# Rows of B and C for two chunks in one transfer, a semaphore for the masks, softplus correction beside the logarithm, and a new order of all slots

**Trace summary.** The page is one execution under the profiler, slowest core; times in us unless marked ns, Lnnn a source line. Parts: engine busy times, 40 slices in busy tenths (PEclk is TensorE's granted clock), DMA queues, the critical chain, the costliest instruction groups (busy, mean ns, idle before and its releaser), DMA issues.

```text
span 542.8 us, 7384 instructions; the slowest of 8 cores (531.2 to 542.8 us)
## 1 busy us (share of the span) xinstructions
PE 425.5 (78%) x2456; PEld 275.7 (51%) x2456; DVE 382.1 (70%) x896; ACT 289.9 (53%) x576; POOL 157.7 (29%) x91
## 2 busy tenths in 40 slices
PE   2778978778778888899996538576867879999983
PEld 1234655455535566798862113122322456888872
DVE  6797735456745722455675799799998875888884
ACT  6214554555543465635356575445554143989883
POOL 5004000103300001010202345998978200132235
PEclk9897999899989999999997566689978976999998
DMA  5062800030005000000006062876862000000001
GB/s 132 3 177 44 241 12 0 2 60 1 1 2 136 1 1 2 1 1 2 1 1 140 26 154 58 166 214 147 172 118 56 2 0 0 2 0 2 1 1 39
DMA packets 19012, 28.70 MB, mean 53 GB/s; under 512 B 1736, under 2 KB 9184, under 8 KB 18848
## 3 DMA queue, kind: packets, MB, share of 16 engines
q1 hardware_dynamic: 18976, 28.25, 22.6%
HBM read 24.31 MB, written 0.66 MB: 46 GB/s over the span
## 4 chain that ended last, share of the span: by engine, by line
PE 40%; DVE 19%; ACT 15%; issue 13%; POOL 10%; DMA 3%; POOLq 0%; SPq 0%; DVEq 0%; ACTq 0%
POOL sb_stack L1765 6%; DVE sb_mx L1030 4%; PE ps_wide L690 3%; PE ps_am L708 3%; PE ps_wide L619 2%; ACT sb_stack L1632 2%; PE ps_bb L793 2%; PE ps_am L793 2%; ACT sb_tmp L1510 2%; ACT sb_stack L1648 2%; PE ps_wide L857 2%; POOL sb_stack L1777 2%; PE ps_wide L692 2%; PE ps_wide L836 2%; DVE ps_wide L1212 1%
## 5 line engine op out<-in xcount | busy, mean ns | idle before, releaser
L836 PE MATMUL ps_wide<-sb_stack,sb_first 128*128 128x512 f32 x128 | 75.1, 727 | 32.7 <-DVE sb_stack L1222 26.8
L1765 POOL TENSOR_TENSOR sb_stack<-sb_stack 128x1024 f32<-128x1024 f32 x32 | 74.6, 2351 | 32.0 <-DVE sb_stack L1230 22.6
L836 PEld LDWEIGHTS ps_wide<-sb_stack,sb_first 128*128 128x128 f32 x128 | 26.7, 226 | 78.6 <-DVE sb_stack L1222 44.7
L1510 ACT ACTIVATE sb_tmp<-ps_wide 128x384 f32<-128x384 f32 x92 | 42.9, 490 | 41.3 <-PE ps_wide L694 27.3
L690 PE MATMUL ps_wide<-sb_masks 128*128 128x256 bf16 x128 | 36.7, 287 | 11.6 <-ACT sb_tmp L1510 8.3
L1725 POOL TENSOR_TENSOR sb_turned<-sb_turned,sb_stack 128x512 f32<-128x512 f32 x16 | 23.2, 1447 | 77.7 <-ACT sb_stack L1648 77.7
L1212 DVE TENSOR_TENSOR_SCAN ps_wide<-ps_am,sb_stack 128x512 f32<-128x512 f32 x32 | 38.4, 1216 | 9.1 <-issue 4.4
L1604 ACT ACTIVATE ps_am<-sb_tmp,sb_rest 128x255 f32<-128x255 f32 x64 | 27.4, 464 | 29.2 <-DVE ps_wide L1212 28.7
L1754 POOL TENSOR_TENSOR sb_rstd<-sb_ve,sb_minus_half 128x4 f32<-128x4 f32 (+1 forms) x10 | 13.0, 1299 | 100.0 <-DVE sb_ve L1328 91.0
L1604 ACT ACTIVATE ps_bb<-sb_tmp,sb_rest 128x255 f32<-128x255 f32 x64 | 27.7, 465 | 24.0 <-DVE ps_wide L1212 12.1
L1030 DVE TENSOR_REDUCE sb_mx<-ps_wide 128x2 f32<-128x512 f32 (+1 forms) x48 | 30.8, 682 | 12.9 <-PE ps_wide L667 12.8
(11 more groups left out here) (240 smaller groups left out, 1172.8 us busy)
## 6 DMA issues: line engine op xcount, KB each, us to landing
sb_stack<-bc_scratch SPq DMA_DIRECT2D x32, 256.0 KB, 6.7
sb_res<-bc_scratch SPq DMA_DIRECT2D x16, 256.0 KB, 6.9
sb_tmp<-bc_scratch SPq DMA_DIRECT2D x16, 256.0 KB, 6.5
sb_k_masked<-sb_tmp SPq DMA_DIRECT2D x32, 96.0 KB
sb_gu_raw<-in_gate_up SPq DMA_DIRECT2D x2, 1024.0 KB, 9.0
sb_w_raw<-in_w SPq DMA_DIRECT2D x1, 1024.0 KB, 8.0
sb_attn<-in_attn SPq DMA_DIRECT2D x1, 704.5 KB, 6.8
sb_rest<-in_rest SPq DMA_DIRECT2D x1, 524.5 KB, 5.3
```

The source lines that it names most:

```text
L836: mm(my.wide.buf(("y", chunks[c][0])), ident[:, :], my.hsr.buf(use), start=False, stop=(use[1:] == (NCH - 1, 1)), skip_group_check=True).t ...
L1510: A(my.pr.buf(use), my.wide.buf(use)[:, 0:PROB], ACT.Exp, scale=SCALE).then_inc(my.wide.sem_free(use), 1)
L1765: G(my.dbr.buf(use).rearrange("p (j d t) -> p j d t", j=2, d=ND), my.brow[:, c % ROW_BUFS, :, :].unsqueeze(2).to_broadcast([P, 2, ND, S]), ...
```

**Timings so far.**

| | us |
|---|---|
| median of 3 runs (lowest to highest) | 546.1 (545.0 to 547.74) |
| the profiled execution's own time | 544.82 |
| its span, slowest core | 542.8 |
| TensorE busy | 425.5 (78%) |
| VectorE busy | 382.1 (70%) |
| ScalarE busy | 289.9 (53%) |
| GpSimd busy | 157.7 (29%) |
| row transfers of B, 32 of 256 KB, issue to landing | 6.7 (median) |

**Computes.**

```python
# L0: rotary causal attention (16 heads of 8), no residual
x = attn_ref(x)
# L0 ffn: causal attention and a mixture of 8 experts (top 2), both residual
x = x + attention(layernorm(x))
x = x + moe_mlp(layernorm(x))
# L1: state-space layer
u, z = split(layer_norm(x) @ W_in.T); u = silu(conv4(u) + conv_b)
dt_in, Bm, Cm = split(u @ W_x.T)                 # 8, 16, 16 columns
dt = softplus(dt_in @ W_dt.T + dt_bias)          # (l, 256)
h[l] = exp(dt*A) * h[l-1] + dt * Bm * u          # (256, 16) states
y = (sum_n h[:, n] * Cm[n] + u*D) * silu(z);  x = x + y @ W_out.T
# L1 ffn: 16 clipped gated experts (top 4)
```

**Modification.** The rows of two neighbouring chunks come in one transfer of 512 KB, issued once the two chunks whose buffers they take are done. The masks leave the group of the attention constants: they have a semaphore of their own, and are loaded behind the second pair's x. Two operations of softplus (the rounding error of 1 + e, and x less that error) move from the dt_u slot to the softplus slot, where the logarithm runs on ScalarE. The order of the slots is new on all five engines.

```diff
 MERGE = {
     "vector": (
...
-        "1100110101001110011010100101011001110110101000101010110000110101101111010100010101101101001001010111"
...
+        "1111001011000110011011010010101001110111001000011010110000101101101111010100101011110101010010011011"
...
-        LOAD_ATTN = [(attn[:, :], inp["attn"]), (masks[:, :], inp["masks"])]
+        LOAD_ATTN = [(attn[:, :], inp["attn"])]
+        LOAD_MASKS = [(masks[:, :], inp["masks"])]
...
                 if c >= ROW_BUFS:
-                    sp.wait_ge(*my.dbr.filled(chunks[c - ROW_BUFS]))
-                sp.dma_start(my.brow[:, c % ROW_BUFS, :, :],
-                             my.bc_dram[seq, 2 * g:2 * g + 2, :].unsqueeze(0).to_broadcast([P, 2, S]))\
-                  .then_inc(my.b_in[c % ROW_BUFS].sem, 16)
+                    for two in range(2):
+                        sp.wait_ge(*my.dbr.filled(chunks[c - ROW_BUFS + two]))
+                at = c % ROW_BUFS
+                sp.dma_start(my.brow[:, at:at + 2, :, :].rearrange("p b j t -> p (b j) t"),
+                             my.bc_dram[seq, 2 * g:2 * g + 4, :].unsqueeze(0).to_broadcast([P, 4, S]))\
+                  .then_inc(my.b_in[at // 2].sem, 16)
...
                 if c >= ROW_BUFS:
-                    for j in range(2):
-                        sp.wait_ge(*my.times_done((*chunks[c - ROW_BUFS], j)))
+                    for two in range(2):
+                        for j in range(2):
+                            sp.wait_ge(*my.times_done((*chunks[c - ROW_BUFS + two], j)))
...
             def chunk(my, c, j):
-                if j == 1 and c + ROW_BUFS < len(chunks):
-                    b_rows(my, c + ROW_BUFS)
-                    c_rows(my, c + ROW_BUFS)
+                ahead = c - 1 + ROW_BUFS
+                if (c % 2, j) == (1, 1) and ahead < len(chunks):
+                    b_rows(my, ahead)
+                    c_rows(my, ahead)
...
             for n, my in enumerate(pairs[1:], 1):
                 sp.dma_start(my.xin[:, :, :], x_dram[n]).then_inc(my.x_loaded.sem, 16)
+            load(LOAD_MASKS, masks_loaded)
...
             def max_pass(my, a, s, g):
 
+                if (a, s, g) == (0, 0, 0):
+                    pe.wait_ge(*ATTN_LOADED)
+                    pe.wait_ge(*MASKS_LOADED)
...
             pe.wait_ge(*FIRST_LOADED)
-            pe.wait_ge(*ATTN_LOADED)
...
                 V.tensor_scalar(my.sp_w, my.sp_e, 1.0, None, ALU.add).then_inc(my.spw_ready.sem, 1)
 
-            def softplus(my):
-
                 dve.wait_ge(*my.spw_ready.at(1))
                 my.steps.note(V.scalar_tensor_tensor(out=my.sp_e, in0=my.sp_w, scalar=-1.0, in1=my.sp_e,
                                                   op0=ALU.add, op1=ALU.subtract))
...
                 my.steps.note(V.tensor_tensor(my.sp_x, my.sp_x, my.sp_e, ALU.subtract))
+
+            def softplus(my):
+
+                dve.wait_ge(*my.spl_ready.at(1))
                 dve.wait_ge(*my.steps.now())
-                dve.wait_ge(*my.spl_ready.at(1))
                 V.tensor_tensor(my.dt[:, :, :].rearrange("p d t -> p (d t)"), my.sp_x, my.sp_l, ALU.add)\
                     .then_inc(my.dt_ready.sem, 1)
```

More of the change, by code:

```diff
@@ L197 @@
     "sync": (
[L198 to L201, removed]
+        "0000101110010001000010001000010001111001110011010000000001010100001100111111101011001110110010111010"
+        "1010010101110100011101010001101101101010111100010110110111011000000111110000110111100100100001100011"
@@ L202 @@
+        "0010111111000111100011110111101110100010100100111011001111011100110010101101001110000100001111010100"
+        "01101111001000010000001"
     ),
     "tensor": (
-        "0001011001000010100000101010101010010101001011001000100100101000101010100110111011011011011010101101"
-        "1011010001010101010110101010110100111001010110111000101111000111111001001111001010001111001001011100"
-        "0000011011100111100011000110110001111111010011011101101110010110010101000100000011010001000001011111"
@@ L207 @@
-        "11111110000000000101110"
+        "0100010011000001100000101010110101000101001011010010010001001000101010100111011011011011011010101101"
+        "1110010001010100110101110011010100110101001110110001111001100001110110010001001100101110011001010110"
+        "0011111101101100100110010111101100010111001110010100011011100111111001101000000001101001000001011111"
+        "11100111100000000101101"
     ),
     "vector": (
-        "0001110001000001001000001111001010010101001001000111000011100000101001011101110101111011010010111000"
@@ L211 @@
-        "1100110101001110011010100101011001110110101000101010110000110101101111010100010101101101001001010111"
-        "1010110100101010101010001010111110101010111100101010101111010100101110010100001010101001100000011111"
-        "11111110000000000110101"
+        "0010010101000001010000010111011001010001010110010000100000011010101001101111001110110011101011101000"
+        "1111001011000110011011010010101001110111001000011010110000101101101111010100101011110101010010011011"
+        "0101010101011101001010101111001101010101110101010010101110101010010111000100010010101001100000011111"
@@ L214 @@
+        "11100111100000000110110"
     ),
     "scalar": (
[L216 to L219, removed]
+        "1000001010010100000101100110001010010011001110001100100000011010011010000111010110011110011101100011"
@@ L220 @@
+        "1111100001011000110101110110100011011001110101001100110000011010111010110011101100011001101110100110"
+        "1010010110010110010011111111001110001001110111010010111010100001010110110011000010100010000001011111"
+        "11100111100000000101101"
     ),
     "gpsimd": (
-        "0000000000001011000001001000000001011100110101000011110110110111011101111101011001111011010101010111"
-        "0001110101111000010010100001110110011100101001001101001101100010110100010110111011001011001010001010"
@@ L224 @@
-        "1101101011010101100001011010101110011001011101001011101111100100001001110010100100101110000010011111"
-        "11011111010000000010101"
+        "0000000010010000110011001010010011001001001101001010000001011000011110011010011101110111101101110110"
+        "1111001111110001101010101100011000110110010000000111000111101001101010101010110010011000111101011010"
+        "1010111010011010001001110111111010101101101110100101010100001001000001110101100101110001000001011111"
+        "11010111110000000001101"
@@ L333, in __init__ @@
                      for buf in (res[:, 0:T], res[:, T:2 * T], tmp[:, 2 * T:3 * T], tmp[:, 3 * T:4 * T])]
+        self.crow_pairs = [buf.rearrange("p (j t) -> p j t", j=4) for buf in (res[:, 0:2 * T], tmp[:, 2 * T:4 * T])]
         self.mx, self.recip = sb("mx", [P, NT, HG, 2, 4]), sb("recip", [P, 2, H // 2])
@@ L406, in __init__ @@
         self.dbc_out = signal("dbc_out")
-        self.b_in, self.c_in = ([signal(f"{n}_in{b}") for b in range(ROW_BUFS)] for n in "bc")
+        self.b_in, self.c_in = ([signal(f"{n}_in{b}") for b in range(ROW_BUFS // 2)] for n in "bc")
         self.spa_ready, self.spw_ready, self.spl_ready = signal("spa_ready"), signal("spw_ready"), signal("spl_ready")
@@ L482, in build_program @@
         LOAD_DOWN = [(down[:, :, :], inp["down"].rearrange("e f c -> f e c"))]
-        first_loaded, attn_loaded, experts0_loaded, experts1_loaded, late_loaded, down_loaded = (
-            sem(f"{n}_loaded") for n in ("first", "attn", "experts0", "experts1", "late", "down"))
-        FIRST_LOADED, ATTN_LOADED, EXPERTS0_LOADED, EXPERTS1_LOADED, LATE_LOADED, DOWN_LOADED = (
+        first_loaded, attn_loaded, masks_loaded, experts0_loaded, experts1_loaded, late_loaded, down_loaded = (
+            sem(f"{n}_loaded") for n in ("first", "attn", "masks", "experts0", "experts1", "late", "down"))
+        FIRST_LOADED, ATTN_LOADED, MASKS_LOADED, EXPERTS0_LOADED, EXPERTS1_LOADED, LATE_LOADED, DOWN_LOADED = (
             (s, 16 * len(loads)) for s, loads in
-            ((first_loaded, LOAD_FIRST), (attn_loaded, LOAD_ATTN), (experts0_loaded, LOAD_EXPERTS0),
+            ((first_loaded, LOAD_FIRST), (attn_loaded, LOAD_ATTN), (masks_loaded, LOAD_MASKS), (experts0_loaded, LOAD_EXPERTS0),
              (experts1_loaded, LOAD_EXPERTS1), (late_loaded, LOAD_LATE), (down_loaded, LOAD_DOWN)))
@@ L549, in c_rows @@
                 if c >= ROW_BUFS:
-                    for j in range(2):
-                        sp.wait_ge(*my.times_done((*chunks[c - ROW_BUFS], j)))
-                sp.dma_start(my.crow[c % ROW_BUFS],
-                             my.bc_dram[seq, NS + 2 * g:NS + 2 * g + 2, :].unsqueeze(0).to_broadcast([P, 2, S]))\
-                  .then_inc(my.c_in[c % ROW_BUFS].sem, 16)
+                    for two in range(2):
+                        for j in range(2):
+                            sp.wait_ge(*my.times_done((*chunks[c - ROW_BUFS + two], j)))
+                at = c % ROW_BUFS
+                sp.dma_start(my.crow_pairs[at // 2],
```

(10 more changed lines are left out.)

**Outcome.** New time over old: 0.985, so faster.

The kernel after takes 538.3 us (median of the runs beside 545.9 us before); the ratio is 0.985, with a 95% interval of 0.981 to 0.989. It is faster, by 7.6 us; 3.8 us were forecast.

What follows compares the result with a forecast made beforehand. VectorE was taken to set the pace from 280 to 430 us; 2.45 us from softplus plus 1.6 from rows of B, about 4 us, gave 542.3 us, range 535 to 550.

Steps and rivals of the forecast that it cites:

- VectorE sets the pace of the scan stage: From 280 to 430 us VectorE sets the pace, busy 26.14 of 30 us from 340 on; only closing its gaps wins time.
- The softplus correction moves into a gap: Before pair 1's convolution VectorE waits 4.14 us; pair 0's two correction operations fill it, so its scan starts 2.45 us earlier.
- The 3.22 us gap: VectorE's gap at 342.51, behind GpSimd's 5.11 us wait for rows of B; paired transfers were to close half, 1.6 us.
- The masks count nothing: GpSimd's 2.42 us wait behind the masks is off the chain, which starts with the transfer of x; nothing counted.
- The new order elsewhere can't be costed: Slot order outside the counted gaps: the rows give no cost for it, so it only widens the range to both sides.
- the sum of 4 us: Total predicted gain: 2.45 us from the softplus correction plus 1.6 from the gap at 342.51, about 4 us.
- the 1.6 us: Half of VectorE's 3.22 us gap at 342.51, counted for paired transfers, which halve the issues but have less lead.

**Why the prediction was right in its direction and too small.**

The main cause of the gain is the new order in which SyncE waits for and issues the transfers that bring rows of B and C. With that order alone, transfers and compute engines as before, the kernel took 542.6 us, 1.1% less than before (ratio 0.986 to 0.992). GpSimd's waits for rows of B fell from 4.9 us in the mean of the cores to 0.2. The scan stage, taken between the reciprocal roots that GpSimd computes for pair 1 ahead of it and behind it, fell from 149.4 and 147.0 us to 143.5 and 143.4 on the two cores whose TensorE was granted full clock there, the length that the kernel after has there. With the softplus correction moved as well, and nothing else, the kernel took 540.9 us (ratio 0.980 to 0.992), as much as the whole change (0.981 to 0.989); so the pairing, the masks' semaphore and the compute engines' new order together add nothing that shows in the time.

On the slowest core of the kernel after the scan stage gave 5.9 us, the entry to the last experts (from the second of those roots to GpSimd's first sum of experts) gave 4.3, and 2.9 were lost ahead of the scan.

- *VectorE sets the pace of the scan stage, and time is won only where one of its gaps closes.* Right for that stage: on the slowest core VectorE's work there stayed the same, its idle time fell from 18.3 to 13.0 us, and the stage from 149.4 to 143.5. The 4.3 us at the entry came outside it, with TensorE's clock.
- *The softplus correction moves into a gap and brings 2.45 us.* The mechanism is right. Moved alone, it shortened the head of the scan stage (from the first root to GpSimd's first product of dt·u with B) by 2.6 us in the mean. In the whole change it brought 1.6 on the slowest core, because ScalarE's copies, which end the gap, came later in the new order. That did not reach the end of the stage there: it takes 143.5 us on this core with SyncE's new order alone, and 143.5 in the whole change. Alone it did not show clearly in the time (547.2 us, ratio 0.993 to 1.001); with SyncE's new order as well the scan stage of cores at full clock was some 1.9 us below that with SyncE's order alone.
- *The 3.22 us gap stands behind late rows of B; paired transfers with a shorter lead close half of it, 1.6 us.* That the rows were late is right. The step failed in its reason and its size. The rows were late because SyncE, in its old order, stood 6.1 us in a wait for GpSimd and 5.5 us in one for VectorE, both for pair 1's buffers, with pair 0's transfer of B behind them. The new order removed GpSimd's waits wholly. The pairing had no part in it: taken out of the kernel after, it left the scan stage at 143.3 us beside 143.0 in the mean, and put on SyncE's new order without the new order of the compute engines it cost what that order had won (547.5 us). The gap was read from the engine that waited and the tile it waited for; the issues on SyncE were not read.
- *The masks count nothing.* GpSimd's wait there is indeed no shorter, 2.56 us beside 2.42, and now ends with the attention constants. The masks had also held TensorE's first operation, which starts at 8.34 us in place of 9.60 on the slowest core; the new order lost that again before 26 us. The semaphore was not tried alone.
- *The new order elsewhere can't be costed.* It hid two terms of some size. Ahead of the scan it cost 2.9 us on the slowest core and 2.2 in the mean; 1.4 of the mean are there by GpSimd's first split of weights (45.8 us before, 47.2 after), behind TensorE's new wait of 2.67 us for pair 1's first normalization. At the entry to the last experts 4.3 us came back, as TensorE's clock stayed at 1.2 GHz for a short time where before it had on some cores stayed there for over 12 us. A delay of two 1.22 us operations at the head of the scan, no order changed, took that away again: entries of up to 29.0 us in place of 24.6, and 0.994 of the time before in place of 0.985, some 5 us.

So the sum of 4 us was half of what came. The scan stage was undercounted by 2, the entry was not seen at all, and the loss ahead of the scan was not either. That the 1.6 us had the right sign was luck: the pairing, which was to bring them, brought nothing, and an order that the sum did not count brought more.

What stays open is which moment keeps the entry short. It is not the arrival alone: before, core 1 reached the entry at 431.88 us and took 24.5 us, core 7 at 431.76 and took 29.0. The kernel after took the short entry on all eight cores of its one profile, and in each of the other runs counted its per-core spans lie within 3.1 us of each other (11.6 in the profile before); whether that is robust was not tried. In the profiles of four runs with parts of the change, 18 cores were granted at most 0.81 of the clock all through the scan stage, and each of them took a long entry (28.4 to 30.6 us); so their means at the entry do not tell what an order does there. The compute engines' new order was not tried alone, so that it costs the 2.2 us ahead of the scan is read from the timeline and not shown by a run.

**What to carry to other kernels.**

An engine that only issues transfers is a queue like any other: a transfer that is free to go stands behind one that waits, here for 11.6 us. When a compute engine waits for a transfer, look up when that transfer was issued, when its buffer came free, and what the issuing engine waited for in between, before thinking about sizes. Larger transfers paid nothing here, and they ask for the buffer to be free in larger pieces, so the waits must be put in order anew. And where the time is that of the slowest core, a stage with two lengths on different cores is worth a look of its own: delaying the work ahead of it can move the time by more than the work itself (here 2.6 us of delay cost some 5).

**What the runs showed of the hardware.**

Of the transfers of 256 KB that SyncE issued one behind the other from 330.05 us on, on the slowest core of the kernel before, the first four took 0.32 to 0.43 us each to issue, and the nine behind them 0.9 to 3.5. The one asked for at 330.42 us reached GpSimd 9.7 us later, where the median from issue to landing is 6.7; so with a backlog both the landing and the issue took longer.

On the cores read above TensorE's clock fell to 1.2 GHz in the middle of a stage, behind 4 us in which the engine was busy for 2.4 to 2.6, and came back after some 4 us on some cores and after more than 12 on others, with the same instructions in the same execution. On core 4 before it stayed low while TensorE was busy for 3.2 to 3.9 of each 4 us. The Trainium skill's page "TensorE: Matmul & The Clock Gate" (What's actually happening) says that what decides the level runs freely and does not begin anew with the kernel, so that the moment of a switch varies. The two lengths on cores of one execution, and the delay of 2.6 us that cost some 5, are consistent with that; no run here shows it.
